# Second layer norm moved into the last two attention tiles of a transformer and scan kernel, with half of the running adds there on VectorE

### What does this kernel compute?

```python
def _L0_conv_ref(x, ln1_w, ln1_b, qkv_w, proj_w, proj_b, ln2_w, ln2_b, fc1_w, fc1_b, fc2_w, fc2_b):
    x_ln = layernorm(jnp.transpose(x, (0, 2, 3, 1)), ln1_w, ln1_b)
    qkv = jnp.einsum('bhwc,oc->bohw', x_ln, qkv_w)
    ...
    scores = jnp.einsum('bhdn,bhdm->bhnm', q, k) * scale
    attn = jax.nn.softmax(scores, axis=-1)
    out = jnp.einsum('bhnm,bhdm->bhdn', attn, v)
    out = jnp.einsum('bchw,oc->bohw', out.reshape(b, c, h, w), proj_w) + proj_b[None, :, None, None]
    x = x + out
    x_ln2 = layernorm(jnp.transpose(x, (0, 2, 3, 1)), ln2_w, ln2_b)
    hdn = jax.nn.gelu(jnp.einsum('bnc,oc->bno', x_ln2.reshape(b, n, c), fc1_w) + fc1_b, approximate=False)
    x_mlp = jnp.einsum('bno,co->bnc', hdn, fc2_w) + fc2_b
    x_mlp = jnp.transpose(x_mlp.reshape(b, h, w, c), (0, 3, 1, 2))
    return x + x_mlp
# second layer: 3x3 convolution, sequences of 8 tokens through a selective scan (32 x 16 states),
# group norm, silu, added to its input
```

### What does the change do?

For chunks 0 to 5 the second norm runs in the steps of the last two attention tiles (the tables at the top give the steps u; a mean's variance comes four steps later), chunk 6 behind the last tile and chunk 7 beside the MLP's first chunks. The square and the weight and bias go to VectorE. In those two tiles VectorE makes the second of GpSimd's two adds of each group, with a semaphore of its own (`s_acc2`), and turning the maxima and adding the heads move two steps later. The first two fc1 stand ahead of the last projection.

```diff
--- before.py
+++ after.py
@@ -78,6 +77,13 @@
 
 
 RING = ring_order()
+MEAN_AT = {0: 0, 4: 1, 8: 2}
+VAR_AT = {4: 0, 8: 1, 12: 2}
+LN_AT = {7: 0, 11: 1, 15: 2}
+EXP_AT = {8: 0, 12: 1, 0: -1}
+CENTRE_AT = {2: 0, 6: 1, 10: 2}
+SCALE_AT = {9: 0, 13: 1, 1: -1}
+ADD_AT = {3 * g + 2: g for g in range(GROUPS_J - 1)}
 RING_FIRST = 2 * TILES + 2
 FIRST_MAXIMA = [(t, q, c) for c in range(NCH) for t in range(2) for q in range(4)]
 FIRST_TURN = 8 * NCH - 4
@@ -177,7 +183,10 @@
 
         used[0] = 0
         xln2, hid = take([N]), take([4, TC])
-        xc2, sq2, rstd2 = (take([NCH, TC]) for _ in range(3))
+        used[0] = 2 * N
+        xc2, rstd2 = take([NCH, TC]), take([4, TC])
+        used[0] = 4 * N
+        sq2 = take([4, TC])
 
         used[0] = 0
         H = take([SLOTS, RB * ST_N * E])
@@ -240,7 +249,8 @@
         ST, OB = 0, 6
         RB3 = (4, 5, 7)
         FC1, FC2 = 0, 4
-        MEAN4, VAR4 = 0, 4
+        MEAN2, VAR2 = 4, 7
+        LONE = 5
         YB, BB = 4, 5
         BANK = {"conv": 6, "turn": 7, "x0": 6, "x1": 7, "z0": 6, "z1": 7, "d0": 6, "d1": 7, "c": 6, "y0": 7,
                 "u0": 6, "u1": 7, "y1": 6, "o": 7}
...
@@ -465,7 +482,9 @@
                     g, tail = r // 2, r == ROUNDS - 1
                     if r == 0:
                         pe.wait_ge(s_oev, START + J)
-                    if r % 2 == 0:
+                    if r % 2 == 0 and g < GROUPS_J - 1 and isinstance(j, int) and j >= NJ - 2:
+                        pe.wait_ge(s_acc2, (2 * b + j - (NJ - 2)) * (GROUPS_J - 1) + g + 1)
+                    elif r % 2 == 0:
                         pe.wait_ge(s_acc, J * GROUPS_J + g + 1)
                     for t in range(2 if tail else 3):
                         k = 3 * r + t
@@ -477,6 +496,25 @@
                     if r % 2 == 1 or tail:
                         mm.then_inc(s_pv, 1)
 
+                L2 = L0 + NCH
+                ring_of = lambda j: RING_START + b * RING_IMAGE + RING_FIRST + j * len(RING)
+
+                def mean2(i):
+                    if i < 6:
+                        pe.wait_ge(s_red, ring_of(NJ - 2 + i // 3))
+                    else:
+                        pe.wait_ge(s_red, ring_of(NJ - 1) + 2 if i == 6 else RING_START + (b + 1) * RING_IMAGE)
+                    if i:
+                        pe.wait_ge(s_xc, START + L2 + i)
+                    nc.tensor.matmul(ps[:, bank2(i, MEAN2), :], w("mean"), x[:, i * TC:i * TC + TC],
+                                     start=True, stop=True).then_inc(s_mean, 1)
+
+                def var2(i):
+                    pe.wait_ge(s_sq, L2 + i + 1)
+                    pe.wait_ge(s_ln, START + L2 + i)
+                    nc.tensor.matmul(ps[:, bank2(i, VAR2), :], w("mean"), sq2[:, i % 4, :],
+                                     start=True, stop=True).then_inc(s_var, 1)
+
                 def turn_max(J, bank, free):
 
                     pe.wait_ge(s_cneg, J + 1)
...
@@ -521,7 +559,13 @@
                         if n == 0 and late is not None:
                             pv_round(*late)
                     if u == 11 and not first:
-                        out_project(J - 1, *in_ring(b, j, "project", real))
+                        out_project(J - 1, *in_ring(b, j, "project", real, has_max))
+                    if norm_chunk(j, MEAN_AT, u) is not None:
+                        mean2(norm_chunk(j, MEAN_AT, u))
+                    if norm_chunk(j, VAR_AT, u) is not None:
+                        var2(norm_chunk(j, VAR_AT, u))
+                    if u == UNITS - 1 and isinstance(j, int) and j == NJ - 1:
+                        mean2(6)
 
                 def attend(j, h, flags, behind):
 
@@ -536,44 +580,16 @@
                 for u in range(2):
                     step(0, u, (True, True, True))
                 heads(pe, attend)
-                tail = b * RING_IMAGE + RING_FIRST + NJ * len(RING)
-                out_project(b * NJ + NJ - 1, RB3[0], tail + 1)
-
-
-                pe.wait_ge(s_red, RING_START + (b + 1) * RING_IMAGE)
...
-
                 G0 = b * NCH
 
                 def fc1(i):
                     G, par = G0 + i, i % 2
                     pe.wait_ge(s_xln, L2 + i + 1)
                     pe.wait_ge(s_gelu, 2 * G + START)
-                    pe.wait_ge(s_ln, START + L2 + NCH)
+                    pe.wait_ge(s_p32, (b + 1) * NJ * UNITS)
                     for n in range(2):
                         nc.tensor.matmul(ps[:, FC1 + 2 * par + n, :], w("w1")[:, 128 * n:128 * n + 128],
                                          xln2[:, ds(i * TC, TC)], start=True, stop=True).then_inc(s_fc1, 1)
-                fc1(0)
 
                 def fc2(i):
                     G, par = G0 + i, i % 2
@@ -583,6 +599,12 @@
                         mm = nc.tensor.matmul(ps[:, FC2, :], w("w2")[:, 128 * n:128 * n + 128],
                                               hid[:, 2 * par + n, :], start=(n == 0), stop=(n == 1))
                     mm.then_inc(s_fc2, 1)
+
+                var2(6)
+                fc1(0)
+                fc1(1)
+                out_project(b * NJ + NJ - 1, LONE, b * RING_IMAGE + RING_FIRST + NJ * len(RING) + 1)
+                mean2(7)
 
                 M0 = b * NM
 
@@ -760,9 +782,9 @@
                                               w("out").rearrange("p (r f) -> p r f", r=RB), start=True, stop=True)
                     mm.then_inc(s_bw, 1)
 
-                fc1(1)
                 fc2(0)
                 fc1(2)
+                var2(7)
                 fc2(1)
                 conv(0, 0, 6, 0)
                 fc1(3)
@@ -782,6 +804,7 @@
                     dt_half(0, 0, n)
                 fc2(5)
                 c_columns(0, 0)
+                pe.wait_ge(s_ln, START + L2 + NCH)
                 b_columns(0, 0)
                 fc1(7)
                 fc2(6)
@@ -918,6 +941,22 @@
                         nc.scalar.activation(p32[:, u % NB, :], src, ACT.Exp, scale=SCALE).then_inc(s_p32, 1)
                         if u in READ_SUMS and not first:
                             read_sums(J - 1, READ_SUMS.index(u) + 1)
+                        if norm_chunk(j, LN_AT, u) is not None:
+                            log_variance2(norm_chunk(j, LN_AT, u))
+                        if norm_chunk(j, EXP_AT, u) is not None:
+                            deviation2(norm_chunk(j, EXP_AT, u))
+
+                L2 = L0 + NCH
+
+                def log_variance2(i):
+                    act.wait_ge(s_var, L2 + i + 1)
+                    if i >= 4:
+                        act.wait_ge(s_z, L2 + i - 3)
+                    nc.scalar.activation(rstd2[:, i % 4, :], ps[:, bank2(i, VAR2), :], ACT.Ln, bias=vec("eps")).then_inc(s_ln, 1)
+
+                def deviation2(i):
+                    act.wait_ge(s_ln, START + L2 + i + 1)
+                    nc.scalar.activation(rstd2[:, i % 4, :], rstd2[:, i % 4, :], ACT.Exp, scale=-0.5).then_inc(s_rstd, 1)
 
                 def read_sums(J, u):
 
@@ -937,24 +976,11 @@
                     nc.scalar.activation(osb[:, :], ps[:, OB, :], ACT.Copy).then_inc(s_oev, 1)
                 nc.scalar.preload_act_table_set("natural_log_exp_and_others")
                 qchunks(act, attend)
+                deviation2(5)
                 for u in range(1, len(READ_SUMS) + 1):
                     read_sums(b * NJ + NJ - 1, u)
-
-                L2 = L0 + NCH
-
...
+                log_variance2(6)
+                deviation2(6)
                 nc.scalar.preload_act_table(ACT.Gelu)
 
                 def mlp(i, par):
@@ -1036,6 +1062,8 @@
                 turned_rows(0)
                 mlp(5, 1)
                 silus(0, 0)
+                log_variance2(7)
+                deviation2(7)
                 dt_parts(0)
                 soft_dt(0)
                 c_rows(0, 0)
@@ -1203,43 +1231,64 @@
                 def attend(j, first, has_next, has_max):
                     J = b * NJ + j
                     real = ring_real(first, has_next, has_max)
-                    bank = lambda what: RB3[RING.index(what) % 3]
+                    bank = lambda what: ring_bank(what, has_max)
                     if has_next:
                         chunk_max(J + 1, RING_START + b * RING_IMAGE + RING_FIRST + j * len(RING), mx1 if first else mx)
                         dve.wait_ge(s_cneg, J + 2)
                     for u in range(UNITS):
-                        if u == 3 and has_next:
+                        if not has_max and u in ADD_AT:
+                            add_to_group(j, J, ADD_AT[u])
+                        if u == 3 + 2 * (not has_max) and has_next:
                             max_rows(J + 1, bank("turn"))
                         for m in maxima_of(u):
                             if has_max:
                                 reduce_tile(j + 2, m, bank(m))
                         if u == 8 and not first:
                             scale_sums(J - 1)
-                        if u == 11 and not first:
```

(99 more changed lines are left out.)

### What did one profiled run look like?

One profiled execution on the slowest core, in us unless ns is written; L12 is line 12 of the kernel. 1 busy time (PEld: TensorE's weight loads), 2 busy tenths in 40 slices (PEclk: granted clock), 3 DMA queues, 4 the chain that ended last, 5 costly groups with the idle time before them and its releaser, 6 DMA issues.

```text
span 6023.5 us, 107977 instructions
## 1 busy us (share of the span) xinstructions
PE 5459.0 (91%) x30032; PEld 2132.0 (35%) x30032; DVE 4603.0 (76%) x6380; ACT 3629.9 (60%) x4222; POOL 4925.5 (82%) x2397
## 2 busy tenths in 40 slices
PE   7999998887799999888779999988878999998887
PEld 2222222455222222345522222234552222223554
DVE  6888883898688888289768888829976888882997
ACT  4676766554467676655447676665544767676454
POOL 4999995798499999589849999958984999995898
PEclk9999999998899999999889999999988999999898
DMA  3000000000300000000030000000002000000000
GB/s 71 0 0 0 0 0 1 1 0 0 71 0 0 0 0 0 1 1 0 0 71 0 0 0 0 0 1 1 0 7 64 0 0 0 0 0 1 1 0 14
DMA packets 34770, 46.75 MB, mean 8 GB/s; under 512 B 5665, under 2 KB 30369, under 8 KB 34465
## 3 DMA queue, kind: packets, MB, share of 16 engines
q1 hardware_dynamic: 34592, 44.47, 3.2%
HBM read 10.63 MB, written 8.39 MB: 3 GB/s over the span
## 4 chain that ended last, share of the span: by engine, by line
PE 74%; DVE 11%; issue 6%; ACT 5%; POOL 2%; DMA 1%; SPq 1%; DVEq 0%; ACTq 0%; POOLq 0%
PE ps L472 20%; PE ps L447 16%; PE ps L457 14%; PE ps L598 4%; PE ps L711 4%; PE ps L674 3%; DVE arena L1264 3%; DVE arena L1158 3%; PE ps L490 2%; ACT ps L1019 1%; DVE arena L1288 1%; PE ps L628 1%; PE ps L641 1%; PE ps L574 1%; PE ps L691 1%
## 5 line engine op out<-in xcount | busy, mean ns | idle before, releaser
L1158 DVE TENSOR_REDUCE arena<-ps 128x1 f32<-128x512 f32 x3840 | 2478.9, 687 | 543.1 <-PE ps L447 541.1
L918 ACT ACTIVATE arena<-ps 128x1024 f32<-128x1024 f32 x2048 | 2082.4, 1025 | 1079.7 <-PE ps L457 1045.4
L1397 POOL TENSOR_TENSOR arena<-arena 128x1024 f32<-128x1024 f32 x640 | 1509.5, 2359 | 314.3 <-ACT arena L918 212.2
L1401 POOL TENSOR_TENSOR arena<-arena 128x1024 f32<-128x1024 f32 x640 | 1550.1, 2422 | 50.2
L472 PE MATMUL ps<-arena 128*32 128x512 f32 x8192 | 1493.9, 607 | 38.5 <-POOL arena L1401 38.5
L475 PE MATMUL ps<-arena,cst 128*32 128x512 f32 x2816 | 1476.1, 607 | 0.0
L447 PE MATMUL ps<-arena 96*128 (+1 forms) x3840 | 1387.0, 385 | 23.1 <-DVEq L1177 20.7
L457 PE MATMUL ps<-arena 98*128 (+1 forms) x4096 | 1231.1, 383 | 8.4 <-ACT arena L918 5.1
L1439 POOL TENSOR_TENSOR arena<-arena 128x1024 f32<-128x1024 f32 x440 | 837.0, 1924 | 150.8 <-DVE ps L1279 146.0
L447 PEld LDWEIGHTS ps<-arena 96*128 (+1 forms) x3840 | 369.7, 96 | 1449.2 <-issue 586.9
L1019 ACT ACTIVATE ps<-ps 128x1024 f32<-128x1024 f32 x448 | 431.6, 1008 | 563.3 <-PE ps L674 562.6
(11 more groups left out here) (129 smaller groups left out, 4700.4 us busy)
## 6 DMA issues: line engine op xcount, KB each, us to landing
arena<-arena SPq DMA_DIRECT2D x192, 128.0 KB, 3.6
x<-x_in SPq DMA_DIRECT2D x16, 512.0 KB, 7.6
out<-arena SPq DMA_DIRECT2D x16, 512.0 KB, 7.2
arena<-arena SPq DMA_DIRECT2D x256, 1.0 KB
cst<-consts_in SPq DMA_DIRECT2D x1, 2000.5 KB, 8.1
arena<-raw_in SPq DMA_DIRECT2D x1, 192.0 KB, 8.2
```

Of the source, the lines that this page charges most:

```text
L918: nc.scalar.activation(p32[:, u % NB, :], src, ACT.Exp, scale=SCALE).then_inc(s_p32, 1)
L1158: nc.vector.tensor_reduce(mx[:, m:m + 1], ps[:, bank, :], AX.X, ALU.max).then_inc(s_red, 1)
L1397: nc.gpsimd.tensor_tensor(acc[:, g % ACCS, :], p32[:, u % NB, :], p32[:, (u + 1) % NB, :], ALU.add).then_inc(s_pair, 1)
L1401: nc.gpsimd.tensor_tensor(acc[:, g % ACCS, :], acc[:, g % ACCS, :], p32[:, (u + 2) % NB, :], ALU.add).then_inc(s_acc, 1)
```

### How long did it take before?

| | |
|---|---|
| time, median of 3 | 6026.1 us (6025.38 to 6027.1) |
| the profiled execution | 6025.06 us, its span 6023.5 us |
| TensorE (PE) busy | 5459.0 us, 91% |
| VectorE (DVE) busy | 4603.0 us, 76% |
| ScalarE (ACT) busy | 3629.9 us, 60% |
| GpSimd (POOL) busy | 4925.5 us, 82% |
| granted TensorE clock, mean | 0.952 |

### Faster or slower?

The edit saved 1.5% of the run time.

The changed kernel takes 5935.8 us (median of 4, 5929.4 to 5937.9), the kernel before 6025.7: a ratio of 0.9847, 95% interval 0.9835 to 0.986. That is 90 us, 22.5 an image. The profiled execution took 5929.4 us. First its page: the span, then each engine's busy time.

The account below looks back on a forecast made before the run. The prediction took a chain behind attention and GpSimd's adds in the last two tiles as bounds. Gains of 26 and 0.5 us less 2 beside the MLP gave 24.5 an image, 98 in all: 5928 us, from 5904 to 5948.

Parts of the forecast that it names:

- the norm's way out of the chain between the attention and the MLP: From the last copy of the attention's sums to the first fc2: 34.7 us becomes about 8.5, gaining 26 an image.
- the new chain: Between that copy and fc2: reciprocal 3.9 us, chunk 6's Ln and Exp 1.3, Gelu table 1.3, two Gelus 1.5.
- Beside the MLP: Chunk 7's norm beside the MLP adds one variance, an Ln and an Exp; charged 2 us an image.
- The two tiles: Last two attention tiles: GpSimd paces them, half its large adds move to VectorE; some 53 us after, gaining 0.5.
- two limits: Per new tile: TensorE's work, about 26 us, or GpSimd's 13.4 and VectorE's about 12 excluding each other, 25.5.
- The strongest other side: Last two tiles: VectorE and GpSimd block at every add, a tile takes 40 us and more, 6045 us; slower 0.02.

### Why was the prediction right?

The prediction said 5928 us, 24.5 us an image: 26 from the norm's way out of the chain between the attention and the MLP, 2 lost beside the MLP, 0.5 won in the last two attention tiles. Measured were 5935.8 us, 22.5 us an image; in the profiled execution of the changed kernel, the fastest of its four, the three terms add up to 24.2 us in the first image and 24.5 in the others. The mechanism was right. That the sum came so close is in part luck: the chain gave 1.2 us more than forecast and the MLP lost 0.5 less, while the tiles came out 2.1 worse, and these nearly cancel.

**The main cause.** The second norm stood between the attention and the MLP as a chain of small steps over four engines. From the last copy of the attention's sums to the first fc2 it took 34.5 us; it now takes 7.26. These 27.2 us an image are the outcome. With the norm moved and GpSimd keeping both its adds the kernel still gained 67 of the 90 us (5957.8 us against 6024.6). With VectorE taking half of the adds and the norm left in its old place it gained 34.5 (5990.1 us). Together they give 90 and not 101, because the norm in the tiles uses up what the adds free. The prediction put 26 on the chain: it took the reciprocal, chunk 6's Ln and Exp, the Gelu table and two Gelus as the new chain, 8.5 us. That was the right chain, and its terms were a little high; the last projection with chunk 7's mean ends at the same moment. In the old place the granted clock was 0.75 in the mean, in the new order it is 1.00; how much of the 27.2 us is the clock's was not separated.

**Beside the MLP.** Charged with 2 us, measured 1.49: chunk 7's variance delays all of TensorE's later matmuls there by 0.9, and its Ln and Exp (1.3 us) stand on ScalarE in front of the scan's step sizes, where 0.7 us of them fills a wait that was there before.

**The two tiles.** This is the term that was mis-sized: a gain of 0.5 us was forecast, and they lost 1.6 in the first image and 1.4 in the others. The prediction read GpSimd as what paced them before, from 52.5 us of adds in 53.7 us. That sum counts a small add and a copy of the tile ahead of them, and 53.7 isn't the length of the two tiles (52.7 between the cuts), but the reading holds: from its first large add in the two tiles to the end of its last copy GpSimd was busy for 50.4 of 51.2 us. With VectorE's adds but without the norm the two tiles took 43.6 us. So GpSimd had paced them, and the adds free 9.2 us an image, which the norm then uses up.

For the new tile the prediction had named two limits: TensorE with the norm's matmuls, 26 us, and the work of VectorE and GpSimd that excludes each other, 25.5. The tile took 25.9 us from projection to projection, 25.6 before, and TensorE was busy for 25.4 us of the first one. Both limits were there, the second a little lower than forecast. With all of GpSimd's large adds taken away the two tiles went from 54.3 to 54.0 us only (5932.6 us). With the norm's means and variances of chunks 0 to 5 made cheap, in bfloat16, a tile took 24.6 us, and TensorE then waited for VectorE's late adds. The two tiles took 51.7 us in the one image in which the granted clock stayed at 1.00 and 53.1 to 54.7 in the three in which it fell at the end, and the time showed nothing of it (5938.0 us). With both edits they fell to 49.9 us, and the time to 5917.8. Each limit hid a part of what the other cost.

What was missed is how the tiles begin and end. Before, TensorE could run ahead of GpSimd at the start: from the last maxima to TensorE's first projection of the heads took 16.3 us, now 18.7, since the norm's matmuls are there from the first step; with these made cheap it is 16.6. What TensorE had run ahead was then paid at the end, from the last projection in the tiles to the copy of the sums: 10.8 us before, now 9.6, and not less, because a wait of 1.1 us for VectorE's last add and chunk 6's mean (1.1 us) stand there. Together +2.4, +0.4 and -1.2 make the 1.6 of the first image.

**The strongest other side** was that the engines block each other at every add and a tile grows to 40 us. The blocking was there, but the worst kernel for it, with the norm in the tiles and all adds on GpSimd, had at most 59.5 us for two tiles. An add of a group follows GpSimd's first add of that group and ends before its next one, so most of them don't meet: VectorE's adds took 1.24 us in the mean.

**What stays open.** The profiled execution is 6.4 us under the median of its four, and the slower ones were not profiled. Their mean granted clock was 0.958 against its 0.959, so a little clock may be the difference, in the tiles or elsewhere; that is not shown. The first image's last reduction of the row maxima, up to which the executed instructions are the same in all kernels, was reached at 933.2 us in the kernel before, at 934.4 in the changed one, and at 938.7 in the kernel with the cheap matmuls, the latest of all, where the granted clock from 100 to 140 us was 0.76 instead of 0.86. And taking GpSimd's large adds away does two things: it ends the waits of the two engines for each other, and it makes the first add of a group shorter (1.22 us on VectorE, 2.43 on GpSimd). Which of them gave the gain together with the cheap matmuls was not separated; the late add for which TensorE waited 2.7 us, behind a scale of 2.01 us instead of 0.69, speaks for the first.

### What carries over to other kernels?

A chain of small steps over four engines was worth 27 of its 34.5 us here when it was taken from between two stages, and cost 1.6 us inside a stage that another engine had paced, once that engine had been relieved: look for a stage with a free engine next to the chain. When one engine's load is taken away to make room, add up the next engine's new load before counting the gain. When removing one limit shows little, remove two before calling it harmless, and look at the stretch in every repetition with its granted clock: the total time hid a gain that one image of four showed whole. An instruction moved to VectorE should be priced beside what GpSimd does at that time, by its operands.

### What did the hardware show beyond expectation?

A VectorE instruction was held until the GpSimd add beside it had ended, or not at all, by its operands. In the changed kernel, VectorE:

```profile
968.63 0.69 DVE L1268 TENSOR_TENSOR arena<-x,ps 128x512 f32<-128x512 f32 x1 [0.20 <-PE ps L509]
969.36 2.56 DVE L1273 TENSOR_TENSOR arena<-arena 128x512 f32<-128x512 f32 x1
```

and GpSimd at the same time:

```profile
969.00 2.36 POOL L1450 TENSOR_TENSOR arena<-arena 128x1024 f32<-128x1024 f32 x1 [1.83 <-ACT arena L941]
```

The subtraction that reads PSUM (L1268) takes its usual 0.69 us, the last 0.32 of them beside GpSimd's add. The square of an SBUF tile (L1273), which alone takes 0.69, begins at 969.36 and ends at 971.92: 2.00 us to the end of the GpSimd add at 971.36, then 0.56. It goes the other way too: the GpSimd add that began at 964.44, 0.18 us behind a square on VectorE, took 2.73 us instead of 2.36.

The Trainium skill says as much in "SBUF — State Buffer": a VectorE instruction with two SBUF inputs contends with a GpSimd instruction that reads SBUF (section "Who interferes with whom"), and the second to issue blocks until the first finishes (section "Summary: rules for kernel authors"). The trace agrees, with the 2.00 us that the square waited.

Multiplying by a weight and adding a bias, with one SBUF tensor as input, is held as well: 0.55 us alone, 1.97 in the mean of one image with the norm in the tiles and all adds on GpSimd. The subtraction that reads PSUM took 672 to 689 ns in all 32 of its executions in that kernel.

TensorE's clock has a part in the end of the tiles. In the kernel with the cheap norm matmuls TensorE waited 2.7 us for VectorE's last add in each of the four images. In the first two its next round took 1.07 us, in the third 0.90, in the fourth 0.63. The granted clock of the end, from the last projection in the tiles to the copy of the sums, was 0.86, 0.75, 0.86 and 1.00, and the end took 12.0, 13.5, 12.2 and 10.5 us. What kept the clock up in the fourth image no run shows. The same 1.07 stood in the kernel before, at 981.6, behind a wait of 2.8 us. In the old place of the norm the granted clock was 0.75 in the mean, between its two levels of 1.2 and 2.4 GHz; in the 7.26 us that are left it is 1.00.
